# Splitting the relu of an expert slot three to one between ScalarE and VectorE

### What does this kernel compute?

```python
# D_MODEL = 128, D_FF = 512, N_EXPERTS = 8
logits = jnp.einsum('bsd,de->bse', x, router_W) + router_b
probs = jax.nn.softmax(logits, axis=-1)
top1 = jnp.argmax(probs, axis=-1)
mask = jax.nn.one_hot(top1, N_EXPERTS, dtype=x.dtype)
gates = mask * probs
h = jax.nn.relu(jnp.einsum('bsd,edf->besf', x, W1) + b1[:, None, :])
y = jnp.einsum('besf,efd->besd', h, W2) + b2[:, None, :]
out = jnp.einsum('bse,besd->bsd', gates, y)
...
x = x + _L0_attn_a_ref(_layernorm(x), ...)
x = x + _L0_ffn_ref(_layernorm(x), ...)
x = x + _L0_attn_b_ref(_layernorm(x), ...)
x = x + _L0_ffn_ref(_layernorm(x), ...)
```

### What was edited?

ScalarE does three of the four relu chunks and VectorE one. TensorE writes three chunks into ScalarE's bank and one into VectorE's, so ScalarE's bank is announced after three products instead of two. Order and count of the products stay as they are.

```diff
+    CA = 3
...
                     act.wait_ge(s_hA[l], i + 1)
                     after(act, s_ye[l], i - NB + 1)
-                    for c in range(C // 2):
+                    for c in range(CA):
                         last = nc.scalar.activation(hT[i % NB][:, c], bank[2 + i % 2][:, c * P:(c + 1) * P], ACT.Relu,
                                                     bias=b1T[:, bass.ds(e * C + c, 1)])
                     last.then_inc(s_rA[l], 1)
...
                     dve.wait_ge(s_hD[l], i + 1)
                     after(dve, s_ye[l], i - NB + 1)
-                    for c in range(C // 2, C):
-                        f = (c - C // 2) * P
+                    for c in range(CA, C):
+                        f = (c - CA) * P
                         last = nc.vector.tensor_scalar(hT[i % NB][:, c], bank[4 + i % 2][:, f:f + P],
                                                        b1T[:, bass.ds(e * C + c, 1)], 0.0, ALU.add, ALU.max)
                     last.then_inc(s_rD[l], 1)
...
                         after(pe, used, i - 1)
-                        for c in range(C // 2):
-                            f = (half * (C // 2) + c) * P
-                            mm = nc.tensor.matmul(bank[2 + 2 * half + i % 2][:, c * P:(c + 1) * P],
+                        for c in range(half * CA, CA + half * (C - CA)):
+                            f = c * P
+                            to = f - half * CA * P
+                            mm = nc.tensor.matmul(bank[2 + 2 * half + i % 2][:, to:to + P],
                                                   w1s[i % NW][:, f:f + P], xsT[i % NB][:], start=True, stop=True)
                         mm.then_inc(ready, 1)
```

### Where does the old version spend its time?

How to read it: one execution, slowest core, us unless ns; L and a number is a source line. 1 busy time by engine, 2 the same in 40 slices (tenths; PEclk the granted TensorE clock), 3 DMA queues, 4 the chain that set the end, 5 groups by cost and what they waited for, 6 DMA issues and landing times.

```text
span 406.2 us, 9427 instructions
## 1 busy us (share of the span) xinstructions
PE 301.9 (74%) x2098; PEld 262.6 (65%) x2098; DVE 251.9 (62%) x997; ACT 150.5 (37%) x415; POOL 199.7 (49%) x256
## 2 busy tenths in 40 slices
PE   0899887765585699999905969296387659999980
PEld 0466555543585699999904858285276659999970
DVE  5467774797585367776735678357638336667750
ACT  1756551221131144443505467236222123444430
POOL 5431448784535544444434136767615543444440
PEclk9999998876598889999965999668569879999995
DMA  8940001015533377565242000112634436766510
GB/s 217 257 124 2 2 18 37 19 37 150 172 99 108 97 204 211 186 175 180 72 135 73 2 0 22 33 41 73 178 105 126 112 111 187 209 182 177 177 34 0
DMA packets 45990, 44.11 MB, mean 109 GB/s; under 512 B 7104, under 2 KB 33761, under 8 KB 45936
## 3 DMA queue, kind: packets, MB, share of 16 engines
q10 hardware_dynamic: 11968, 20.62, 17.8%
q1 hardware_dynamic: 29424, 14.34, 14.0%
q0 software_dynamic: 4544, 8.54, 6.1%
HBM read 32.92 MB, written 11.46 MB: 109 GB/s over the span
## 4 chain that ended last, share of the span: by engine, by line
PE 46%; issue 13%; DVE 13%; ACT 7%; ACTq 6%; POOL 5%; another core or an unknown queue 3%; DMA 3%; DVEq 1%; POOLq 0%; SPq 0%
PE pair L1262 13%; PE pair L1248 9%; PE bank L1248 3%; PE pair L1077 2%; ACTq L624 2%; ACTq L623 2%; PE pair L1152 2%; POOL sorted L441 2%; DVE stats L681 2%; PE pair L1119 2%; PE pair L1085 2%; PE bank L1052 2%; PE pair L1187 2%; DMA wox<-in_L_attn_a_W_o 1%
## 5 line engine op out<-in xcount | busy, mean ns | idle before, releaser
L1262 PE MATMUL pair<-w2s,hT 128*128 x624 | 91.8, 293 | 11.5 <-ACT hT L615 7.4
L1262 PEld LDWEIGHTS pair<-w2s,hT 128*128 128x128 f32 x624 | 81.2, 203 | 16.9 <-issue 15.5
L441 POOL DMA_INDIRECT sorted<-rows,place x64 | 65.1, 1017 | 32.5 <-issue 27.7
L1248 PE MATMUL pair<-xsT,w1s 128*128 128x128 f32 x472 | 71.8, 293 | 2.0 <-ACT xsT L608 2.0
L1248 PEld LDWEIGHTS pair<-xsT,w1s 128*128 128x128 f32 x472 | 64.9, 208 | 2.6 <-ACT xsT L608 2.6
L447 POOL DMA_INDIRECT out<-ys,xs x39 | 38.2, 979 | 57.1 <-DVE ys L987 42.2
L977 DVE TENSOR_SCALAR hT<-pair,b1T 128x128 f32<-128x128 f32 x156 | 47.6, 346 | 24.4 <-remote 8.7
L447 POOL DMA_INDIRECT x_mid<-ys,xs x39 | 38.5, 986 | 48.2 <-DVE ys L987 33.2
L987 DVE SCALAR_TENSOR_TENSOR ys<-pair,xs 128x128 f32<-128x128 f32 x78 | 27.2, 349 | 30.6 <-PE pair L1262 13.8
L969 DVE SCALAR_TENSOR_TENSOR xs<-b2b,xs 128x128 f32<-128x128 f32 x78 | 27.4, 352 | 17.2 <-DVE xsn L961 13.0
L615 ACT ACTIVATE hT<-pair,b1T 128x128 f32<-128x128 f32 x80 | 25.1, 364 | 28.1 <-issue 11.9
(11 more groups left out here) (160 smaller groups left out, 494.8 us busy)
## 6 DMA issues: line engine op xcount, KB each, us to landing
w1s<-in_L_ffn_W ACTq DMA_DIRECT2D x78, 256.0 KB
xs<-sorted SPq DMA_DIRECT2D x78, 66.0 KB
rows<-in_L_attn_a_x SPq DMA_DIRECT2D x8, 256.0 KB, 5.4
w2s<-in_L_ffn_W SPq DMA_DIRECT2D x8, 256.0 KB, 5.3
rows<-x_mid SPq DMA_DIRECT2D x8, 256.0 KB, 5.0
sorted<-pad SPq DMA_DIRECT2D x30, 66.0 KB, 3.2
sorted<-rows,place POOLq DMA_INDIRECT x64
x_mid<-ys,xs POOLq DMA_INDIRECT x39
```

The costliest lines, as they stand in the source:

```text
L441: pool.indirect_dma_start(sorted_rows[l], bass.IndirectOffsetOnAxis(ap=place[:, t:t + 1], axis=0), rows[:, t, :], None).then_inc(s_sent[l] ...
L1248: mm = nc.tensor.matmul(bank[2 + 2 * half + i % 2][:, c * P:(c + 1) * P], w1s[i % NW][:, f:f + P], xsT[i % NB][:], start=True, stop=True)
L1262: mm = nc.tensor.matmul(bank[6 + i % 2][:, 0:P], hT[i % NB][:, c], w2s[:, bass.ds(e, 1), c, :].rearrange("p o d -> p (o d)"), start=(c == ...
```

### How fast was the old version?

| what | value |
|---|---|
| median of 3 runs | 408.11 us (406.7 to 408.25) |
| the profiled execution's own time | 407.95 us |
| its span in the trace | 406.2 us |
| PE busy | 301.9 us (74%) |
| PEld busy (weight loads, beside PE) | 262.6 us (65%) |
| DVE (VectorE) busy | 251.9 us (62%) |
| POOL (GpSimd) busy | 199.7 us (49%) |
| ACT (ScalarE) busy | 150.5 us (37%) |
| relu on DVE, L977 | x156, 47.6 us, mean 346 ns |
| relu on ACT, L615 | x156, 48.9 us (25.1 + 23.8), mean 364 ns |
| steady slots of the first mixture | about 148 to 200 us |
| steady slots of the second mixture | about 340 to 390 us |

### Did it help?

The edit cost 0.89% of the run time.

The changed kernel took 411.45 us, median of 10 runs (409.69 to 413.9), against 407.93 us for the kernel before in 10 runs (406.7 to 408.77): ratio 1.0089, interval 1.0065 to 1.0114. It is slower by 3.5 us. The profiled execution took 412.64 us, its span is 410.8 us.

A forecast was written before the change was run, and what follows sets the result against it. ScalarE's instruction stream was taken to bound the weight-fetching slots: 46 slots at 0.09 us of sequencer time give 4.1 us, plus perhaps 0.3, so 408.1 + 4.4 = 412.5 us, range 409.0 to 420.0.

The forecast's parts named there:

- That ScalarE sets the turn: Slots that also fetch weights: ScalarE's instruction stream sets the pace, 2.04 us a turn, and TensorE waits for it.
- That only the sequencer's part of a chunk is paid, not its own time on the engine: Paced slots, ScalarE: the third chunk costs its sequencer time, not all of its 0.27 us on the engine.
- The price of a chunk, estimated at 0.09 us: ScalarE's sequencer time for one more chunk, 0.09 us; the fetch issue would move from 0.86 to 0.95 us.
- That VectorE's saved chunk is worth about nothing: Paced slots: one chunk per slot moved off VectorE, which isn't the limit there, saves about nothing.
- The sum: Whole kernel: 46 paced slots x 0.09 = 4.1 us, plus perhaps 0.3; 408.1 + 4.4 = 412.5 us.
- 0.3 us of small terms: The later first-half signal and the longer last relu, adding perhaps 0.3 us.
- The rival that forecast 420.5 us: ScalarE's queue doesn't run ahead, so each paced slot pays 0.27 us: 46 x 0.27 = 12.4 us; chance 0.15.
- The other way out that was named: Extra dispatch hides wholly in the register load before the fetch; VectorE's 0.27 us saved in about six routing slots counts: 406.5 us.

### Why was the prediction right in its outcome, and which step of it was wrong?

The kernel was forecast at 412.5 us, slower by about 4.4 us; it took 411.45 us, slower by 3.5 us.

The main cause: in the steady slots of both mixtures ScalarE's instruction stream, not its datapath and not TensorE, sets the turn (the time from one copy of transposed rows to the next), because each turn holds a copy, a register load, the relus with a register operation each, a second register load and the issue of a weight fetch. The third relu chunk lengthened that turn from 2.03 to 2.14 us, and the thirty steady intervals of the two mixtures by 2.4 and 3.0 us. That ScalarE is busy only 41% of the span says nothing against it, as register work and fetch issues aren't counted as busy.

**That ScalarE sets the turn: right.** TensorE's second product, the one with W2, started 0.13 us behind the end of ScalarE's relu, before and after. With the fetches issued by SyncE the turn fell to 1.90 us in slots whose rows had come in time, with two chunks on ScalarE and with three alike. TensorE's busy time hides this: in the kernel before it is counted as busy for 60.4 of the 61.7 us of the first mixture's steady stretch. Its wait shows only in the starts of its weight loads: from the first product's to the second's it took 1.02 to 1.08 us before and 1.14 after, and 0.89 where SyncE issued the fetches.

**That only the sequencer's part of a chunk is paid, not its own time on the engine: right, and this decided between 3.5 and some 12 us.** (That own time was put at 0.27 us and measured 0.25.) The prediction had read this from two relus and a copy that came closer together behind the last fetch than in the steady slots: the sequencer had gone ahead of the engine. Two runs show it. With chunks 0 and 1 done by one instruction of 256 columns, the engine's time per slot was 0.10 us above the kernel before, the number of instructions the same, and the fetch was issued 0.86 us behind the relu's start as before; the turn was 2.03 us and the kernel took 404.6 us where the kernel before took 406.4. With the third chunk's bias read at a fixed address, which takes away one register operation and nothing of the engine's 0.88 us, the turn was 2.07 us, and the kernel took 404.95 us where the kernel before took 404.62. The Trainium skill, "Perfetto Trace Analysis", section "Sequencer Loop", says that the sequencer pushes engine instructions into a queue, while it executes control instructions itself. The traces agree: engine time was hidden, a register operation (about 0.07 us) was not.

**The price of a chunk, estimated at 0.09 us: a little low.** The turn grew by 0.11 us. With the bias at a fixed address it had grown by only 0.04, so about 0.07 is the register operation for the address, and the remaining 0.04 is put down to the dispatch of the relu.

**That VectorE's saved chunk is worth about nothing: wrong.** It holds in the steady slots: with one more instruction of 128 columns on VectorE the turn stayed at 2.14 us. But in the first eight intervals of each mixture (from slot 0's relu on ScalarE to slot 8's) VectorE also routes the last tokens and builds the slot table in many short dependent steps, and its instructions follow one another nearly without a gap. From its first relu to the finished table of the last stage VectorE took 13.48 us before and 12.32 after in the first mixture, 14.46 and 13.57 in the second. The first mixture:

```profile
109.43 0.61 DVE L977 TENSOR_SCALAR hT<-pair,b1T 128x128 f32<-128x128 f32 x2 [2.49 <-issue]
...
122.91 0.23 DVE L928 SCALAR_TENSOR_TENSOR rtab<-skip,gone,slot_p 1x22 int32<-1x22 f32 x1
```

(kernel before, VectorE's timeline), and after:

```profile
109.92 0.35 DVE L979 TENSOR_SCALAR hT<-pair,b1T 128x128 f32<-128x128 f32 x1 [2.49 <-PE pair L1251]
...
122.24 0.23 DVE L930 SCALAR_TENSOR_TENSOR rtab<-skip,gone,slot_p 1x22 int32<-1x22 f32 x1
```

Five slots' relus fall in this stretch, each shorter by one chunk of about 0.26 us, 1.3 us in all, of which 1.16 show. The first eight intervals became shorter by 1.5 and 1.0 us in the two mixtures. Over ten such runs of eight intervals, from all kernels with one chunk on VectorE, the mean was 29.9 us, over the four with two chunks 31.2. With the three-to-one split in the first nine slots alone and the old split behind them, the kernel was faster than the one before, by a ratio of 0.9963 (0.9928 to 0.9997). The prediction had named this gain, but only as the way to a faster kernel, and left it out of its sum. That the gain comes through VectorE's work is less sure than that it is there. Giving VectorE a second, useless instruction undid it in the first mixture (31.06 us) but not in the second (29.84). And VectorE's time to the finished table was 13.9 us in the mean of those four with two chunks and 13.0 in the mean of the ten with one. Two cases stand out: 13.51 us in the first mixture of the kernel that splits three to one in its first nine slots alone, and 12.74 in the second mixture of the one with the useless instruction. No run explains these two.

**The sum.** The forecast was 46 slots at 0.09 us, 4.1, and 0.3 us of small terms, 4.4 us. The traces have +5.4 us in the steady intervals, as many as 49 turns at 0.11, and -2.5 in the first ones: +2.9, beside 3.5 us between the medians. So the steady term was 1.3 us too small and a gain of 2.5 us was left out; that the two errors partly cancel, and the sum came within 1 us of the measured time, is in part luck. The 0.3 us for the later announcement of the bank and the longer last relu were not measured by themselves.

**The rival that forecast 420.5 us** (a queue that doesn't run ahead, 0.27 us paid per slot) is refuted by the same measurements: the turn grew by 0.11 us. The other way out that was named, the extra dispatch hidden in the register load ahead of the fetch and only VectorE's saving left (406.5 us), failed in its first half: the fetch issue moved by 0.11 us.

### What carries over to other kernels?

Before work is given to an engine with a low busy share, add up the turn of its stream from the timeline, gaps and issues included: when copy, gap, relu, gap and fetch issue come to the whole turn and the next engine starts just behind its last instruction, it is the limit. Then what an extra instruction costs, while the engine's own work still fits into the turn, is its dispatch and its register operations; wider instructions, or an address that needs no computing, cost less than the engine time suggests. Before issues are moved out of a full stream, add up the stream that gets them too. Read the ramp of a loop apart from its steady part: the same move lost 0.11 us per steady slot and won about 1.3 us in each ramp, and a split by slot kept the gain without the loss, though by a margin that only just clears the noise.

### What did the runs show of the hardware beyond what was expected?

- A register operation ahead of a relu on ScalarE cost about 0.07 us of the stream; what is left of the chunk's 0.11 us for handing over the relu itself is about 0.04.
- One relu of 256 columns and one of 128 took 0.73 us together, three of 128 took 0.88, two of 128 took 0.63.
- On SyncE a register load with the issue of a transfer took 1.1 to 1.2 us of the stream each (187.70 to 188.80 us, 186.53 to 187.70 us). With the weight fetches among the row loads SyncE turned in 2.27 us, with 0.3 us of waiting for a weight buffer in 50 us, and the kernel took 417.5 us, though the turn of a slot whose rows had come was 0.13 us shorter. The Trainium skill, "Trainium Kernel Development and Optimization", section "Key Constraints", says that issuing transfers from several engines only saves the sequencer's issue time. Here that issue time was part of ScalarE's turn, and it did go; it came back on SyncE, where it became the limit.
